# GpSimd out of the early barriers, with all edge scatters as one stream

## The chip, the cores and the metric

The kernel runs on one core of one Trainium2 chip. The metric is the device time of one execution in microseconds, lower is better. Before the change three runs took 6020.26, 6022.01 and 6064.12 us (median 6022.01).

## What is computed

Node features `x` (3125 x 256) pass through eight layers, each `x = x + layer(layernorm(x))`. Graph layers use the edge list `src`, `dst` (53125 edges after self loops, "graph 1"); the second layer also uses a list of its own of 32768 edges on 2048 nodes ("graph 2"). The first layer is the one around the change:

```python
H = l2_normalize_rows(x)
deg = segment_sum(ones_like(dst), dst, n)        # src, dst with self loops
dinv = rsqrt(maximum(deg, 1e-30))
z_local = segment_sum((H @ W_gcn)[src] * (dinv[src] * dinv[dst])[:, None], dst, n) + b_gcn
z_global = beta / n * (H @ (H.T @ H) @ W_V)
return l2_normalize_rows(relu(z_local + z_global))
```

The second layer weighs four experts per node by attention over graph 2.

## The kernel before

An edge list becomes a dense table of counts in HBM, one cell for a pair of nodes, and the aggregations of all later layers are matmuls with tiles of that table. Nodes come in 25 tiles of 128. A table is made in three steps: SyncE writes it with ones on the diagonal; a sorting network (`sort_edges`, L152, on VectorE with TensorE and ScalarE for the steps across partitions) brings equal edges together and yields cells and counts; then GpSimd writes the counts with indirect DMAs, 128 cells each (`Scatter.run`, L388, the DMA at L403): 416 for graph 1, 256 for graph 2.

`Scatter.run(pool, start, end, progress, in_flight)` issues scatters `start` to `end` of one list. They form groups of eight; before a group it waits until the group `in_flight` places earlier has landed, and with `progress` it raises a semaphore once for each landed group. Graph 1 runs with two groups in flight, graph 2 with one.

The program is a row of stages (`stage`, L53). In a stage each engine has its own instructions; then all five engines meet at a barrier, and the stage's semaphores are cleared and used again. So the scatters are dealt out by hand over the stages (`at`, `behind_sort` in `build`, L2293): graph 1's scatters 0 to 11 at the end of the first sort, then up to 22 beside the attention weights (`score_weights`), 38 beside the layer norm (`layernorm`, tag l0g_ln), 59 beside the Gram matrix H'H, 64 beside the degree stage ("dinv"), 84 and 104 beside the products with W and with the Gram matrix (`product_nm`, tags l0g_w and l0g_z), 216 beside the sort of graph 2's edges ("sort2"), and the last 200 beside the first aggregation. Graph 2's follow: 24 at the end of that stage, 12 in `add_unit_rows`, 12 in the next layer norm, 208 beside the experts (`experts_apart`).

The first aggregation (`aggregate_as_landed`, L959) works while the table fills. Edges are sorted by source tile, so tiles of the table are complete in order. There are 30 units: six slices of source tiles (5, 5, 5, 5, 3 and 2 tiles) times five groups of five destination tiles. SyncE loads a slice when the semaphore `landed_groups` has reached a number that the kernel computed from the edges. For each unit VectorE clamps the tiles (L1120), TensorE multiplies (L1065) and transposes the tiles for a mask (L1082, seven quads of four in a unit of five tiles), ScalarE reads the quads (L1041), VectorE takes the sums (L1093, L1098) and finishes the mask (L1104). GpSimd first makes three small constants there (L1012 to L1015).

Of the kernel before, what the change touches and what calls it, by code (L numbers as in the profile page):

```python
# [50 lines left out]

@contextmanager
# [327 lines left out]
class Scatter:  # L380
# [10 lines left out]
    def run(self, pool, start, end, progress=None, in_flight=1):  # L391
        if start == 0:
            pool.wait_ge(*self.clean)
        for j in range(start, end):
            k, i = divmod(j, self.window)
            if i == 0 and k >= in_flight:
                self.wait_group(pool, k - in_flight)
                if j == start and in_flight == 1 and k >= 2:
                    self.wait_group(pool, k - 2)
                if progress is not None:  # L400
                    pool.sem_inc(progress, k - in_flight + 1 if j == start else 1)
# [4 lines left out]
        if end == self.n:  # L406
            for k in range(2):
                pool.wait_ge(self.landed[k], 16 * sum(1 for j in range(self.n) if j // self.window % 2 == k))
            if progress is not None:
                pool.sem_inc(progress, in_flight)  # L410


def scatter_beside(block, beside):

    if beside is not None:
        @block.gpsimd
        def _(pool):
            scatter, start, end, *in_flight = beside
            scatter.run(pool, start, end, None, *in_flight)
# [99 lines left out]
def mask_and_degrees(nc, tag, table, nt, gt, far, ident, degree, beside=None):  # L519
# [4 lines left out]
    with Scope(nc, tag) as s:  # L524
# [5 lines left out]
        with stage(nc, tag, *[f"panel_in{u}" for u in range(gt)], *[f"mask_out{u}" for u in range(gt)],  # L530
# [3 lines left out]

            if beside is not None:
                @block.gpsimd
                def _(pool):
                    scatter, start, end = beside
                    scatter.run(pool, start, end)
# [72 lines left out]
def layernorm(nc, tag, c, x, xn, fm=None, unit=False, ahead=(), beside=None, blank=None):  # L612
# [3 lines left out]
    with Scope(nc, tag) as s:  # L616
# [5 lines left out]
        with stage(nc, tag, "stat", "agg", "eps", "root", "step", "done", "turned", "out", "blank_set") as (  # L622
                block, stat, agg, eps, root, step, done, turned, out, blank_set):
            if beside is not None:
                @block.gpsimd
                def _(pool):
                    scatter, start, end, *in_flight = beside
                    scatter.run(pool, start, end, None, *in_flight)

# [107 lines left out]
def product_nm(nc, tag, fm, w, width, store, beside=None):  # L737
# [3 lines left out]
    with Scope(nc, tag) as s:  # L741
        acc = s.ps("acc", [P, 8, 512])
        with stage(nc, tag, "done", "stored") as (block, done, stored):
# [15 lines left out]

            scatter_beside(block, beside)  # L760
# [198 lines left out]
def aggregate_as_landed(nc, tag, c, table, far, h, out, scale, filling, start, nexts):  # L959
# [13 lines left out]
    with Scope(nc, tag) as s:  # L973
# [4 lines left out]
        node = s.sb("node", [P, T])  # L978
        at_src = s.sb("at_src", [P, T, 2 * HEAVY], F32R)
        place = s.sb("place", [2 * HEAVY, cols])  # L980
        at_dst = s.sb("at_dst", [2 * HEAVY, cols], F32R)
        heavy = s.sb("heavy", [2 * HEAVY, 2 * D], F32R)
        unit = s.sb("unit", [P, 1])
# [3 lines left out]
        with stage(nc, tag, *[f"counts_in{u}" for u in range(n_ring)], "counts_set", "high_set", "low_set", "places_set",  # L987
                   "unit_set", "src_set", "dst_set", "heavy_sum", "heavy_set", "sums_ready", "half_out", "sums_free", "quad_ps",
                   "quad_read", "masked", "mask_out0", "mask_out1", "landed_groups") as (block, *sems):
            counts_in = sems[:n_ring]  # L990
            (counts_set, high_set, low_set, places_set, unit_set, src_set, dst_set, heavy_sum, heavy_set, sums_ready, half_out,
             sums_free, quad_ps, quad_read, masked, mask_out0, mask_out1, landed_groups) = sems[n_ring:]
# [17 lines left out]
            @block.gpsimd  # L1010
            def _(pool):
                pool.memset(unit[:], 1.0).then_inc(unit_set, 1)  # L1012
                pool.iota(node[:], pattern=[[P, T]], base=0, channel_multiplier=1,
                          allow_small_or_imprecise_dtypes=True).then_inc(places_set, 1)
                pool.iota(place[:], pattern=[[1, cols]], base=0, channel_multiplier=0,  # L1015
                          allow_small_or_imprecise_dtypes=True).then_inc(places_set, 1)
                filling.run(pool, start, filling.n, landed_groups, 2)
                scatter, first, last = nexts
                scatter.run(pool, first, last)

            @block.scalar
            def _(act):
# [11 lines left out]
                act.wait_ge(unit_set, 1)  # L1034
# [52 lines left out]
            def _(dve):  # L1087
# [18 lines left out]
                dve.wait_ge(places_set, 1)  # L1106
# [6 lines left out]
                dve.wait_ge(places_set, 2)  # L1113
# [631 lines left out]
def gat(nc, tag, c, fm, w_cols, heads, table, far, nt, out, eps, tail=None, bias=None,  # L1745
# [6 lines left out]
    with Scope(nc, tag) as s:  # L1752
# [19 lines left out]
        product_nm(nc, tag + "_h", fm, wx, w_cols + 2 * heads, store, beside_h)  # L1772
# [103 lines left out]
def experts(nc, tag, c, fm, x, gate, n_e, layers, last_w, last_bias, beside=None):  # L1876
# [6 lines left out]
    with Scope(nc, tag) as s:  # L1883
# [7 lines left out]
        with stage(nc, tag, "gate_in", "hid_ready", *[f"act{i}" for i in range(nl)], "y_ready", "y_free") as (  # L1891
# [39 lines left out]
            def _(pool):  # L1931
                for g in range(T // G1):
                    wait_y(pool, g, G1 - 1 - ny_all)
                    pool.tensor_copy(gate_c[:], gate_fm[:, g * chunk:(g + 1) * chunk]).then_inc(gate_in, 1)
                    if beside is not None:
                        scatter, start, end = beside
                        scatter.run(pool, *[start + (end - start) * (g + i) // (T // G1) for i in range(2)])
# [74 lines left out]
def experts_apart(nc, tag, fm, n_e, w1, b1, w2, b2, parts, besides):  # L2012
# [5 lines left out]
    with Scope(nc, tag) as s:  # L2018
# [4 lines left out]
        with stage(nc, tag, "hid_ps", "hid_ready", "y_ps", "y_read", "part_out0", "part_out1") as (  # L2023
                block, hid_ps, hid_ready, y_ps, y_read, part_out0, part_out1):
            part_out = [part_out0, part_out1]

            @block.gpsimd
            def _(pool):
                for scatter, start, end in besides:
                    scatter.run(pool, start, end)  # L2030
# [60 lines left out]
def add_parts(nc, tag, x, gate, parts, n_e, beside=None):  # L2091
# [4 lines left out]
    with Scope(nc, tag) as s:  # L2096
        ring = s.sb("ring", [P, n_ring, n_e, D])
        with stage(nc, tag, *[f"part_in{k}" for k in range(n_ring)], "added") as (block, *sems):
# [23 lines left out]
            scatter_beside(block, beside)  # L2122

# [9 lines left out]
def add_unit_rows(nc, tag, x, a, bias=None, beside=None):  # L2133
# [3 lines left out]
    with Scope(nc, tag) as s:  # L2137
        sq = s.sb("sq", [P, 2, D])
        ss = s.sb("ss", [P, T])
        with stage(nc, tag, "biased", "squared", "root", "step", "added") as (block, biased, squared, root, step, added):  # L2140
            scatter_beside(block, beside)

# [130 lines left out]
def score_weights(nc, small, a, beside):  # L2273

    with stage(nc, "wa", "step") as (block, step):
# [13 lines left out]

        scatter_beside(block, beside)  # L2290


def build(nc, a, out):  # L2293
# [7 lines left out]
    with Scope(nc, "all") as top:  # L2301
# [33 lines left out]
        c.back_landed = [top.cx.enter_context(nc.semaphore(f"back{b}_landed")) for b in range(2)]  # L2335
        small.landed = small_landed
        first = Scope(nc, "first")
# [5 lines left out]
        count1 = first.sb("count1", [P, order1.blocks, P])  # L2343
        scatter1 = Scatter(order1, table1, cell1, lambda b, p: count1[:, b, p:p + 1], landed[0], (table_set[0], 16 * T), 8)
        scatter2 = Scatter(order2, table2, cell2, lambda b, p: count2[:, b, p:p + 1], landed[1], (table_set[1], 16 * T2), 8)
        at = (12, 22, 38, 59, 64, 84, 104)
        behind_sort = 216
# [32 lines left out]
        with stage(nc, "start", "set", "signs_set", "pad", "xin", "ids_in", "eye", "clear", "groups_set", *counted, *order) as (  # L2380
# [5 lines left out]
            def _(pool):  # L2386
# [43 lines left out]
                pool.wait_ge(groups_set, 5)  # L2430
                pool.wait_ge(clear, 7)
                pool.wait_ge(sems[5], 2)
                scatter1.run(pool, 0, at[0], None, 2)

            @block.sync
            def _(sp):
# [15 lines left out]
                sp.wait_ge(xin, 16 * 7)  # L2452

# [11 lines left out]
        score_weights(nc, small, a, (scatter1, at[0], at[1], 2))  # L2465
        l0_gnn_start(nc, c, x, xt0, w0, gw, h0, z0, degree, dinv, scatter1, at[1:])
# [18 lines left out]
        l0_gnn(nc, c, x, h0, z0, bias0, table1, far1, dinv, (scatter1, behind_sort), scatter2)  # L2485
        first.__exit__(None, None, None)
        for name, part in PARTS:
            part(nc, c, a, x, (table1, far1, table2, far2), dinv, scatter2)
# [3 lines left out]
def l0_gnn_start(nc, c, x, xt, w, gw, h, z, degree, dinv, scatter, at):  # L2492


    layernorm(nc, "l0g_ln", c, x, h, xt, unit=True, beside=(scatter, at[0], at[1], 2))
    with Scope(nc, "l0gg") as q:
# [3 lines left out]
        with stage(nc, "l0g_gram", "gram_ps", "gram_sb", "gw_ps") as (block, gram_ps, gram_sb, gw_ps):  # L2500
# [20 lines left out]

            scatter_beside(block, (scatter, at[1], at[2], 2))
    with Scope(nc, "dinv") as q:
# [8 lines left out]
        with stage(nc, "dinv", "clamped", "root", "step", "listed") as (block, clamped, root, step, listed):  # L2532
# [33 lines left out]
            def _(pe):  # L2566
# [5 lines left out]

            scatter_beside(block, (scatter, at[2], at[3], 2))
    product_nm(nc, "l0g_w", xt, w[:, 0], D,
               lambda dve, t, ps: dve.tensor_scalar(h[:, t, :], ps, dinv[:, t:t + 1], None, ALU.mult),
               (scatter, at[3], at[4], 2))
    product_nm(nc, "l0g_z", xt, gw, D, lambda dve, t, ps: dve.tensor_scalar(z[:, t, :], ps, 0.1 / N, None, ALU.mult),
               (scatter, at[4], at[5], 2))


def l0_gnn(nc, c, x, h, z, bias, table, far, dinv, filling, scatter):
    aggregate_as_landed(nc, "l0g_agg", c, table, far, h, z, dinv, *filling, (scatter, 0, 24))
    add_unit_rows(nc, "l0g_end", x, z, bias, beside=(scatter, 24, 36))


def l0_ffn(nc, c, a, x, tables, dinv, scatters):
    hd, ne = 4, 4
    cells2 = scatters
    parts = nc.dram_tensor("l0f_parts", (P, T, ne, D), F32, kind="Internal").ap()
    with Scope(nc, "l0f") as s:  # L2590
# [3 lines left out]
        with Scope(nc, "l0fw") as q:  # L2594
# [10 lines left out]
                 (rows[:, 2], across(a["L0_ffn_ln_beta"], hd * ne))]],  # L2605
                beside=(cells2, 36, 48))
            settle(nc, "l0f_settle", c, 0)
            experts_apart(nc, "l0f_moe", xt, ne, w1, b1, w2, b2, parts, [(cells2, 48, cells2.n)])
# [56 lines left out]
def normal_input(nc, tag, c, x, xt, ahead=(), beside=None):  # L2665
# [765 lines left out]
```

## Time and profile before

| | us |
|---|---|
| median of three runs | 6022.01 |
| span of the profiled execution | 6013.7 |
| first stage with graph 1's sort | 0 to 215 |
| attention weights, layer norm, Gram, degrees, two products | 215 to 377 |
| sort of graph 2 | 377 to 566 |
| first aggregation | 566 to 1112 |
| its end and the next layer norm | 1112 to 1164 |
| experts of the second layer | from 1164 |

The span is that of one execution taken by the hardware profiler, from its first to its last instruction; each run's time holds some microseconds around it. Busy time leaves out waiting. A row of the timeline gives start, duration, engine, line, operation, output and input tile, count, and in brackets the idle time of the engine before it and what ended it; "issue" and "remote" are waits whose end the profile can't name. The clock of TensorE is given as a share of 2.4 GHz.

### The profile page before, as it was taken

The page shows a single profiled execution, that of the slowest core. Times are in us where ns is not written, and L with a number is a line of the kernel's source. Part 1 is how long each engine was busy: PE and PEld are TensorE (multiplying, and loading weights), DVE is VectorE, ACT ScalarE, POOL GpSimd, SP SyncE. Part 2 cuts the span into 40 slices and gives each one's busy share as a digit, 9 for nine tenths or more (in the row PEclk, how much of TensorE's full clock was granted, in tenths as well). Part 3 has the DMA queues.
Part 4 walks back from the last instruction along what each step waited for, and adds up shares of the span by engine and source line. Part 5 has one row for each costly group of instructions (what it writes and reads, how often), then busy time and mean ns, then how long its engine had stood idle before and what let it go on. Part 6 is the DMA issues. An engine that isn't in the chain of part 4 may idle for free. (4 is left out here: it accounts for less than half of the span.)

```text
span 6013.7 us, 59963 instructions
## 1 busy us (share of the span) xinstructions
PE 4319.0 (72%) x18528; PEld 2852.9 (47%) x18528; DVE 3275.9 (54%) x6398; ACT 2152.1 (36%) x4165; POOL 1217.9 (20%) x1470
## 2 busy tenths in 40 slices
PE   1332129699568496978999499899589397989567
PEld 1231027477411275766777222322377365756356
DVE  8533016611398756972112798897588445453513
ACT  5100003311378303542222388788366221021212
POOL 1365750365032001100000121211011110000042
PEclk9965559899678798998999699899699698999778
DMA  9101017311644383540000244444254333644176
GB/s 354 77 1 33 12 50 241 112 40 36 203 148 153 116 253 132 190 118 15 0 0 11 92 163 146 137 162 124 90 186 158 117 105 125 203 138 135 68 227 208
DMA packets 460072, 733.36 MB, mean 122 GB/s; under 512 B 114081, under 2 KB 258974, under 8 KB 453004
## 3 DMA queue, kind: packets, MB, share of 16 engines
q1 hardware_dynamic: 410012, 690.18, 35.0%
q0 software_dynamic: 30096, 19.30, 1.1%
q10 hardware_dynamic: 19680, 20.48, 1.0%
q8 instruction: 131, 2.15, 0.2%
q14 instruction: 153, 1.25, 0.1%
HBM read 587.26 MB, written 147.21 MB: 122 GB/s over the span
## 5 line engine op out<-in xcount | busy, mean ns | idle before, releaser
L1411 PE MATMUL l2g_a_agg_acc<-all_x,l2g_a_h 128*65 128x512 f32 (+1 forms) x1400 | 650.3, 590 | 23.9 <-ACT l2g_a_agg_flat L1436 21.1
L403 POOL DMA_INDIRECT table<-first_count,first_cell x416 | 411.0, 988 | 362.4 <-issue 313.8
L1509 DVE SCALAR_TENSOR_TENSOR all_x<-all_x,l2g_a_agg_counts 128x512 f32<-128x512 f32 (+1 forms) x700 | 404.6, 626 | 121.2 <-ACT all_x L1459 120.8
L1448 ACT ACTIVATE l2g_a_agg_z<-l2g_a_agg_z 128x512 f32<-128x512 f32 (+1 forms) x700 | 344.3, 538 | 145.0 <-PE l2g_a_agg_z L1391 120.7
L1459 ACT ACTIVATE all_x<-l2g_a_agg_z 128x512 f32<-128x512 f32 (+1 forms) x700 | 353.4, 567 | 0.5 <-PE l2g_a_agg_z L1400 0.5
L894 PE MATMUL l3g_agg_acc<-l3g_agg_halves,l3g_agg_exact 128*128 128x512 f32 x1250 | 304.2, 398 | 53.0 <-DVE l3g_agg_exact L947 48.1
L2003 DVE SCALAR_TENSOR_TENSOR all_x<-l1f_moe_py,l1f_gate,all_x 128x256 f32 x200 | 96.8, 484 | 439.8 <-PE l1f_moe_py L1960 439.8
L403 POOL DMA_INDIRECT table<-all_count,all_cell x256 | 255.7, 999 | 374.6 <-PEq L57 232.1
L1411 PEld LDWEIGHTS l2g_a_agg_acc<-all_x,l2g_a_h 128*65 128x65 f32 x1400 | 174.7, 148 | 285.6 <-issue 206.2
L1646 PE MATMUL l1g_gat_agg_acc<-l1g_gat_h,l1g_gat_agg_p 128*128 128x257 f32 x1250 | 283.9, 387 | 21.0 <-DVE l1g_gat_agg_p L1735 14.2
L1082 PE MATMUL l0g_agg_pt<-all_ident,l0g_agg_exact 128*128 128x128 f32 x625 | 105.7, 299 | 268.7 <-ACT l0g_agg_mask L1041 218.4
L1646 PE MATMUL l2g_b_agg_acc<-l2g_b_h,l2g_b_agg_p 128*128 128x257 f32 x1250 | 281.7, 385 | 19.6 <-DVE l2g_b_agg_p L1735 12.8
L894 PEld LDWEIGHTS l3g_agg_acc<-l3g_agg_halves,l3g_agg_exact 128*128 128x128 f32 x1250 | 237.3, 191 | 115.7 <-DVE l3g_agg_exact L947 48.7
L1987 ACT ACTIVATE l1f_moe_hid<-l1f_moe_ph,l1f_vec 128x640 f32<-128x640 f32 x160 | 141.5, 884 | 418.4 <-PE l1f_moe_ph L1974 418.4
L1646 PEld LDWEIGHTS l1g_gat_agg_acc<-l1g_gat_h,l1g_gat_agg_p 128*128 128x128 f32 x1250 | 237.9, 193 | 64.5 <-DVE l1g_gat_agg_p L1735 21.5
L1646 PEld LDWEIGHTS l2g_b_agg_acc<-l2g_b_h,l2g_b_agg_p 128*128 128x128 f32 x1250 | 236.2, 192 | 62.3 <-DVE l2g_b_agg_p L1735 20.1
L1041 ACT ACTIVATE l0g_agg_mask<-l0g_agg_pt,l0g_agg_unit 128x512 bf16<-128x512 f32 (+3 forms) x175 | 103.0, 639 | 426.8 <-remote 266.0
L1082 PEld LDWEIGHTS l0g_agg_pt<-all_ident,l0g_agg_exact 128*128 128x128 f32 x625 | 74.0, 148 | 302.7 <-ACT l0g_agg_mask L1041 246.1
L2088 DVE TENSOR_TENSOR l0f_moe_part<-l0f_moe_py,l0fw_b 128x256 f32<-128x256 f32 x100 | 42.5, 425 | 312.5 <-PE l0f_moe_py L2065 244.8
L947 DVE TENSOR_SCALAR l3g_agg_exact<-l3g_agg_counts 128x640 fp32r<-128x640 f32 x250 | 123.3, 493 | 147.3 <-PE l3g_agg_acc L894 142.2
L1974 PE MATMUL l1f_moe_ph<-l1f_xt,l1f_w 128*128 x640 | 184.4, 442 | 0.0
L1960 PE MATMUL l1f_moe_py<-l1f_w,l1f_moe_hid 128*128 128x256 f32 x800 | 179.7, 380 | 5.3 <-ACT l1f_moe_hid L1987 5.3
(796 smaller groups left out, 9290.0 us busy)
## 6 DMA issues: line engine op xcount, KB each, us to landing
l3g_agg_counts<-table SPq DMA_DIRECT2D x250, 320.0 KB
l2g_a_agg_counts<-table SPq DMA_DIRECT2D x300, 256.0 KB, 4.5
table<-counting_eye_rows SPq DMA_DIRECT2D x25, 1600.0 KB, 38.2
l0g_agg_counts<-table SPq DMA_DIRECT2D x125, 320.0 KB
l1g_agg_counts<-table SPq DMA_DIRECT2D x125, 320.0 KB
l2g_a_agg_mask<-far SPq DMA_DIRECT2D x50, 800.0 KB, 4.3
l1g_gat_agg_counts<-table SPq DMA_DIRECT2D x150, 256.0 KB, 4.0
l2g_b_agg_counts<-table SPq DMA_DIRECT2D x150, 256.0 KB, 3.8
```

Of the source, the lines that this page charges most:

```text
L403: pool.indirect_dma_start(self.table, bass.IndirectOffsetOnAxis(ap=self.cell[:, b, p:p + 1], axis=0), self.count(b, p), None, bounds_check ...
L894: last = pe.matmul(acc[:, to % n_banks, :], exact[:, i % n_exact, j * P:(j + 1) * P], halves[:, k, :], start=(k == 0), stop=False, skip_gr ...
L947: dve.tensor_scalar(exact[:, i % n_exact, :], counts[:, i % n_ring, :], WHOLE, None, ALU.min).then_inc(counts_set, 1)
L1082: last = pe.transpose(pt[:, at % 2, (piece - 4 * q) * P:(piece - 4 * q + 1) * P], exact[:, (block_at[u] + kk) % n_exact, j * P:(j + 1) * P ...
L1411: pe.matmul(to, rhs(t, r * per + h), p[:, u % n_p, 0:n], start=(t == 0), stop=(t == nt - 1), skip_group_check=True).then_inc(summed, 1)
L1448: act.activation(z[:, u % nz, 0:n], z[:, u % nz, 0:n], ACT.Relu, scale=1.0 - SLOPE).then_inc(bent, 1)
L1459: act.activation(p[:, u % n_p, 0:n], z[:, u % nz, 0:n], ACT.Exp).then_inc(exp_ready, 1)
L1509: dve.scalar_tensor_tensor(out=w, in0=w, scalar=1.0, in1=counts[:, b % n_counts, 0:n], op0=ALU.min, op1=ALU.mult).then_inc(weighted, 1)
L1646: last = pe.matmul(acc[:, j, 0:width], p[:, u % n_p, j * P:(j + 1) * P], rhs(t, 0), start=(t == 0), stop=(t == nt - 1), skip_group_check=True)
L1960: last = pe.matmul(py[:, ny % 4, 0:D], hid[-1][:, e % nh[-1], k, tt * P:(tt + 1) * P], last_w[:, e, k, :], start=(k == 0), stop=(k == k_la ...
L1974: last = pe.matmul(ph[:, nb % 2, j, 0:half], w[:, e, k, m * P:(m + 1) * P], rhs, start=(k == 0), stop=(k == kk - 1))
L1987: act.activation(hid[kind][:, e % nh[kind], m, :].rearrange("p (j n) -> p j n", j=2), ph[:, nb % 2, :, 0:half], func, bias=bias[:, e, m:m ...
```

## The change

A `Stretch` takes the place of the stages' own blocks and barriers from the start of the kernel to the end of the experts. In it stages share one block, every stage has semaphores of its own, and at a stage's end SyncE, TensorE, ScalarE and VectorE meet at a counter; GpSimd is not part of it. GpSimd's program in the stretch is then: the constants, all 416 scatters of graph 1 (two groups in flight, raising `landed_groups` throughout), a wait for graph 2's sort, all 256 scatters of graph 2 (one group in flight). The `beside` arguments that dealt out the scatters go. The three constants of the first aggregation are made in the first stage. SyncE waits for eight instead of no constants in the first stage, and for graph 1's cleared table in the second sort.

```diff
+class Stretch:
+    def __exit__(self, *a):
+        Stretch.now = None
+        self.cx.__exit__(*a)
+        if a[0] is None:
+            self.nc.all_engine_barrier(sems_to_clear=range(SEM0, SEM0 + self.used))
...
+    def meet(self):
+        self.meetings += 1
+        met, arrived = self.met, 4 * self.meetings
+        @self.block.sync
+        def _(sp):
+            sp.drain().then_inc(met, 1)
+            sp.wait_ge(met, arrived)
...
 def stage(nc, name, *names):
     with ExitStack() as cx:
+        if Stretch.now is not None:
+            yield (Stretch.now.block, *Stretch.now.semaphores(cx, name, names))
+            Stretch.now.meet()
+            return
...
-    def run(self, pool, start, end, progress=None, in_flight=1):
-        if start == 0:
-            pool.wait_ge(*self.clean)
-        for j in range(start, end):
+    def run(self, pool, progress=None, in_flight=1):
+        pool.wait_ge(*self.clean)
+        for j in range(self.n):
             k, i = divmod(j, self.window)
             if i == 0 and k >= in_flight:
                 self.wait_group(pool, k - in_flight)
...
-                pool.wait_ge(groups_set, 5)
-                pool.wait_ge(clear, 7)
+                pool.memset(c.unit[:], 1.0).then_inc(groups_set, 1)
...
                 pool.wait_ge(sems[5], 2)
-                scatter1.run(pool, 0, at[0], None, 2)
+                scatter1.run(pool, c.landed_groups, 2)
...
+                sp.wait_ge(groups_set, 8)
...
             @block.gpsimd
             def _(pool):
-                scatter1.run(pool, at[-1], behind_sort, None, 2)
+                pool.wait_ge(sems[5], 2)
+                scatter2.run(pool)
             @block.sync
             def _(sp):
+                sp.wait_ge(table_set[0], 16 * T)
                 sp.wait_ge(table_set[1], 16 * T2)
...
             experts_apart(nc, "l0f_moe", xt, ne, w1, b1, w2, b2, parts)
+        stretch.__exit__(None, None, None)
```

## Rows read from the trace of the kernel before

**Rows 1.** The page: span, and the costliest groups of instructions.
```profile
span 6013.7 us, 59963 instructions
...
L403 POOL DMA_INDIRECT table<-first_count,first_cell x416 | 411.0, 988 | 362.4 <-issue 313.8
```

**Rows 2.** Windows: stretch, length, busy (count) of PE PEld DVE ACT POOL, clock, DMA, GB/s.
```profile
231.00:261.00 30.00, 10.60 (x50) 10.18 (x50) 19.76 (x82) 8.08 (x15) 15.79 (x16) 0.90 0.01 1
261.00:297.00 36.00, 28.28 (x109) 21.86 (x108) 0.69 (x1) 0.67 (x2) 20.44 (x21) 0.83 0.02 1
297.00:307.00 10.00, 1.72 (x8) 1.11 (x6) 3.76 (x21) 0.23 (x1) 4.87 (x5) 0.50 0.01 1
307.00:344.00 37.00, 28.42 (x100) 22.38 (x100) 10.88 (x24) 0.00 (x0) 19.46 (x20) 0.78 0.02 1
344.00:377.00 33.00, 25.01 (x102) 19.58 (x100) 9.88 (x25) 0.00 (x0) 19.48 (x20) 0.91 0.02 1
377.00:566.00 189.00, 15.64 (x51) 10.33 (x52) 70.62 (x275) 5.39 (x14) 110.40 (x112) 0.50 0.01 1
566.00:1112.00 546.00, 268.93 (x1304) 198.84 (x1302) 209.14 (x487) 111.70 (x202) 222.98 (x227) 0.74 0.34 113
...
1164.00:1480.00 316.00, 315.04 (x1299) 248.18 (x1300) 36.37 (x86) 61.63 (x77) 202.51 (x208) 0.99 0.12 36
```

**Rows 3.** Timeline of GpSimd: first and last scatters of its streams.
```profile
198.11 1.19 POOL L403 DMA_INDIRECT table<-first_count,first_cell  x1 [171.38 <-issue]
...
378.88 0.97 POOL L403 DMA_INDIRECT table<-first_count,first_cell  x1 [7.47 <-SPq L57]
...
522.11 1.02 POOL L403 DMA_INDIRECT table<-first_count,first_cell  x1 [0.31 <-issue]
...
569.01 1.10 POOL L403 DMA_INDIRECT table<-first_count,first_cell  x1 [0.17 <-issue]
...
753.15 0.97 POOL L403 DMA_INDIRECT table<-first_count,first_cell  x1 [0.30 <-issue]
...
821.66 0.97 POOL L403 DMA_INDIRECT table<-first_count,first_cell  x1 [1.82 <-issue]
...
834.26 0.97 POOL L403 DMA_INDIRECT table<-first_count,first_cell  x1 [1.82 <-issue]
...
1177.60 0.97 POOL L403 DMA_INDIRECT table<-all_count,all_cell  x1 [1.96 <-DMA table<-all_count,all_cell]
...
1189.49 0.97 POOL L403 DMA_INDIRECT table<-all_count,all_cell  x1 [1.96 <-DMA table<-all_count,all_cell]
```

**Rows 4.** View by windows: slices of sort 2, the aggregation and the experts.
```profile
612.80:766.80 154.00, 16.57 (x55) 11.04 (x55) 7.90 (x18) 4.49 (x7) 114.14 (x117) 0.52 0.05 11
911.46:921.65 10.19, 9.39 (x51) 7.29 (x51) 7.02 (x17) 4.06 (x7) 0.00 (x0) 1.00 0.71 241
...
440.00:460.00 20.00, 1.23 (x4) 0.93 (x4) 3.47 (x14) 0.39 (x1) 15.43 (x16) 0.50 0.02 1
380.00:400.00 20.00, 1.22 (x4) 0.93 (x4) 17.19 (x70) 0.32 (x1) 15.33 (x15) 0.50 0.02 1
1177.60:1189.50 11.90, 11.90 (x50) 9.27 (x49) 0.85 (x2) 3.18 (x4) 7.80 (x9) 1.00 0.02 2
```

**Rows 5.** Timeline: TensorE and its weight loads (PEld), and VectorE in sort 2.
```profile
617.29 0.37 PE L1082 MATMUL l0g_agg_pt<-all_ident,l0g_agg_exact 128*128 128x128 f32 x1 [2.45 <-issue]
...
618.69 0.18 PEld L1082 LDWEIGHTS l0g_agg_pt<-all_ident,l0g_agg_exact 128*128 128x128 f32 x1 [1.93 <-issue]
...
620.08 0.37 PE L1082 MATMUL l0g_agg_pt<-all_ident,l0g_agg_exact 128*128 128x128 f32 x1 [2.42 <-issue]
...
533.18 0.29 DVE L249 TENSOR_TENSOR counting_x<-counting_x 128x128 f32<-128x128 f32 x1 [1.60 <-remote]
```

**Rows 6.** Timeline of VectorE: sums taken for the first and fourth unit.
```profile
586.35 2.05 DVE L1093 SCALAR_TENSOR_TENSOR first_z<-l0g_agg_acc,all_dinv,first_z 128x256 f32<-128x256 f32 x5
...
883.73 2.05 DVE L1093 SCALAR_TENSOR_TENSOR first_z<-l0g_agg_acc,all_dinv,first_z 128x256 f32<-128x256 f32 x5 [4.40 <-remote]
```

More of the change, by code:

```diff
@@ L49, with __init__, __enter__, semaphores @@
 SEM0 = 150
+class Stretch:
+    now = None
+    def __init__(self, nc):
+        self.nc, self.used, self.meetings, self.cx = nc, 0, 0, ExitStack()
+    def __enter__(self):
+        self.met = self.cx.enter_context(self.nc.semaphore("met", num=SEM0))
+        self.used = 1
+        self.block = self.cx.enter_context(self.nc.Block())
+        Stretch.now = self
+        return self
+    def __exit__(self, *a):
[3 more added lines that the diff above has]
+            self.nc.all_engine_barrier(sems_to_clear=range(SEM0, SEM0 + self.used))
+    def semaphores(self, cx, name, names):
+        sems = [cx.enter_context(self.nc.semaphore(f"{name}_{s}", num=SEM0 + self.used + i)) for i, s in enumerate(names)]
+        self.used += len(names)
+        return sems
+    def meet(self):
[5 more added lines that the diff above has]
+            sp.wait_ge(met, arrived)
+        @self.block.tensor
+        def _(pe):
+            pe.drain().then_inc(met, 1)
+            pe.wait_ge(met, arrived)
+        @self.block.scalar
+        def _(act):
+            act.drain().then_inc(met, 1)
+            act.wait_ge(met, arrived)
+        @self.block.vector
+        def _(dve):
+            dve.drain().then_inc(met, 1)
+            dve.wait_ge(met, arrived)
 @contextmanager
@@ L405, in run @@
                                     oob_is_err=False).then_inc(self.landed[k % 2], 16)
[L406 to L419, printed above, removed]
+        for k in range(2):
+            pool.wait_ge(self.landed[k], 16 * sum(1 for j in range(self.n) if j // self.window % 2 == k))
+        if progress is not None:
+            pool.sem_inc(progress, in_flight)
 class InDegrees:
@@ L516, in pe_sum, with mask_and_degrees @@
         last.then_inc(self.used[eng], 1)
-def mask_and_degrees(nc, tag, table, nt, gt, far, ident, degree, beside=None):
+def mask_and_degrees(nc, tag, table, nt, gt, far, ident, degree):
     n_pad = nt * P
@@ L533, in mask_and_degrees @@
             panel_free, turned_ps, copied, masked, summed = sems[2 * gt:]
[L535 to L539, printed above, removed]
             @block.sync
@@ L623, in layernorm @@
                 block, stat, agg, eps, root, step, done, turned, out, blank_set):
[L624 to L628, printed above, removed]
             if ahead:
@@ L956, in _, with aggregate_as_landed @@
                 take(ng - 1)
-def aggregate_as_landed(nc, tag, c, table, far, h, out, scale, filling, start, nexts):
+def aggregate_as_landed(nc, tag, c, table, far, h, out, scale, filling):
     n_pad = T * P
@@ L1008, in _ @@
                                      ).then_inc(counts_in[i % n_ring], 16)
[L1010 to L1019, printed above, removed]
             @block.scalar
@@ L2025, in experts_apart @@
             part_out = [part_out0, part_out1]
[L2027 to L2030, printed above, removed]
             @block.sync
@@ L2270, in fetch, with score_weights @@
         self.n = 16 * len(pairs)
-def score_weights(nc, small, a, beside):
+def score_weights(nc, small, a):
     with stage(nc, "wa", "step") as (block, step):
@@ L2483, in build, with l0_gnn_start @@
         early.__exit__(None, None, None)
[L2485 removed]
+        l0_gnn(nc, c, x, h0, z0, bias0, table1, far1, dinv, scatter1)
         first.__exit__(None, None, None)
         for name, part in PARTS:
[L2488 removed]
+            part(nc, c, a, x, (table1, far1, table2, far2), dinv, stretch)
         l3_ffn(nc, c, a, x, (table1, far1, table2, far2), dinv, scatter2, out)
[L2492 to L2495 removed]
+def l0_gnn_start(nc, c, x, xt, w, gw, h, z, degree, dinv, scatter):
+    layernorm(nc, "l0g_ln", c, x, h, xt, unit=True)
     with Scope(nc, "l0gg") as q:
@@ L2571, in _, with l0_gnn, l0_ffn @@
                           ).then_inc(listed, 1)
-            scatter_beside(block, (scatter, at[2], at[3], 2))
     product_nm(nc, "l0g_w", xt, w[:, 0], D,
[L2575 to L2586, printed above, removed]
+               lambda dve, t, ps: dve.tensor_scalar(h[:, t, :], ps, dinv[:, t:t + 1], None, ALU.mult))
+    product_nm(nc, "l0g_z", xt, gw, D, lambda dve, t, ps: dve.tensor_scalar(z[:, t, :], ps, 0.1 / N, None, ALU.mult))
+def l0_gnn(nc, c, x, h, z, bias, table, far, dinv, filling):
+    aggregate_as_landed(nc, "l0g_agg", c, table, far, h, z, dinv, filling)
+    add_unit_rows(nc, "l0g_end", x, z, bias)
+def l0_ffn(nc, c, a, x, tables, dinv, stretch):
     hd, ne = 4, 4
-    cells2 = scatters
     parts = nc.dram_tensor("l0f_parts", (P, T, ne, D), F32, kind="Internal").ap()
```

66 lines of the change are left out of this document (29 added, 37 removed).

## Prediction

> **What bounds the kernel now.** I read the page first, for size: the 416 scatters of graph 1 are 411 us of GpSimd time, and most of the idle time between them is "issue", that is, no wait that the profile shows [rows 1]. GpSimd is not the busiest engine, so the question is what it does to the stages beside it. The view by windows, one stage to a row, says that the early stages keep no engine full: sort 2 takes 189 us with 71 us of VectorE, the aggregation that runs while the table fills takes 546 us with 269 us of TensorE [rows 2]. The timeline of GpSimd shows no starving of the scatters either: 145 of them run from 569.0 to 753.2 at a pitch of 1.28 us (184.1 / 144), later eight take 12.6 us (821.7 to 834.3) [rows 3].
>
> The cause is seen in short slices of the same view [rows 4]. Sort 2 does the same kind of step all along; between 380 and 400, just after its stream of scatters began at 378.9, VectorE finishes 70 instructions in 20 us, between 440 and 460 only 14. That is 20 / 14 = 1.43 us for one. A unit of the aggregation (25 tiles) takes 154.0 us from 612.8 to 766.8 and 10.19 us once graph 1's scatters are over. The slow unit has 55 matmuls and 55 weight loads: 154.0 / 110 = 1.40 us each. Single instructions show that this is not one semaphore that comes late: a matmul, a weight load and the next matmul start 1.40 us apart, with no increment among them [rows 5]. So beside a long unbroken stream each engine finishes about one instruction in 1.4 us, whatever its size. The spell outlasts the stream: sort 2's last scatter is issued at 522.1, and at 533.2 VectorE still waits 1.6 us [rows 3, 5]. Where scatters of graph 2 go out with one group in flight, eight in 11.9 us, TensorE is busy for all 11.9 us of such a group [rows 3, 4]: that stream costs nothing. What bounds the early part is thus this spell, not the landing of the table. How the cores share what they wait for, the trace doesn't say.
>
> **What it costs today.** In the aggregation the first sums are taken at 586.4 and those of the fourth unit at 883.7 [rows 6]; at 10.2 us a unit the latter would be at 617, so 267 us of the 546 are the spell and an undisturbed aggregation takes 546 - 267 = 279 us. Sort 2 has 275 VectorE instructions [rows 2]; at 20 / 70 us each these are 79 us, and with 14 hops through TensorE and ScalarE of some 1.8 us (an estimate, from what is left of its fast stretches) 104 us instead of 189.
>
> **The change part by part.** (1) The stream. Today it is cut by seven barriers up to sort 2, after 5 to 21 scatters each; the stages there are slowed only in their last microseconds. After the change nothing cuts it: it begins at 198.1 as before and goes on for 416 scatters. Bounds for its end: all at 1.28 us, 198 + 415 x 1.28 = 729; all at 12.6 / 8 = 1.575 us, 852. I take what the aggregation's own stream did, 145 at 1.28 and the rest at 1.575: 198 + 186 + 427 = 811, and 14 us for the spell to run out (sort 2: 11; 145 x (1.40 - 1.28) = 17), so 825. The spell set in by 44 us in the aggregation (569.0 to 612.8); here that is 198 + 40 = 238, inside the layer norm.
>
> (2) What gets done in the spell. The stages move under it with all their instructions, and each is counted at 1.40 us on the engine that carries the chain [rows 2]. Layer norm: the statistics are over by 238; 25 aggregates, 9 small steps and 2 normalised tiles on VectorE, 36 x 1.4 = 50; then 50 transposes with their 50 weight loads, 140; it ends at 428. Gram: 109 + 108, 304 us, at 732. The degree stage: 21 on VectorE and 8 matmuls in one chain, 41 us, 773. Four-engine barriers on the way, some three instructions each, 15 us: 788. Then 37 us are left, 26 of the 200 of the product with W. So at 825 the kernel has done what it had done at about 312 before.
>
> (3) After the spell. Rest of that product 0.87 x 28.4 = 25, second product 25 and a barrier 2 (their TensorE time [rows 2]), sort 2 104, the aggregation 279, all tables landed: 825 + 25 + 27 + 104 + 279 = 1260. Before, this point is 1112. Loss: 148 us. The landing waits of the aggregation's loads, which the reordering serves, were no cost to begin with, so an earlier table buys nothing.
>
> (4) Graph 2's scatters start when sort 2 ends, about 980, and need 256 x 11.9 / 8 = 381 us: over at about 1360, soon after the experts begin (1260 + 52, as today 1112 to 1164). They were hidden beside the experts, which TensorE fills (315 of the 316 us shown [rows 2]), so moving them out gains nothing there. Beside the aggregation I price them at nothing, by the experts' slice [rows 4]; if that cover fails, see the last rival. The stages behind have no scatter and no other edit.
>
> (5) Barriers without GpSimd, the three constants made early, and SyncE's two added waits (on constants made before the first sort is over, and on the cleared table, without which graph 1's first scatter doesn't start): no row prices them one by one. A stage's barrier leaves gaps of some microseconds; a dozen stages give 0 to -20 us, and late waits on SyncE 0 to +5, where nothing but barriers follows them. Before 825 any gain is swallowed, since GpSimd sets the end of the spell. Taken as 0.
>
> The TensorE clock follows: in the slow slices the granted clock is 0.50 to 0.52, the level of 1.2 GHz, at full pace 1.00 [rows 4]; at 1.4 us an instruction it doesn't matter.
>
> A page speaks against this. The Trainium skill, "DMA: Bandwidth & Descriptors", section "Anatomy of one DMA — SWDGE (gpsimd) path", calls the semaphore write that ends a DMA "essentially free" and puts the fixed cost into completion latency, which nobody here waits for. By that, scatters in flight cost other engines nothing and the time would be the first rival's; the slices [rows 4] don't agree, with 1.40 us an instruction.
>
> Sum: the profiled execution spans 6013.7 [rows 1], 8.3 us under the median of the runs, so span and runs carry the same stages. 6013.7 + 148 is a span of 6162; as a run 6022 + 148 = **6170 us**.
>
> **The rivals.** First, the spell is not the stream's doing, or doesn't reach the early stages: the table is full at 729, sort 2 is over at about 460 and the aggregation only waits for landings, ending some 30 us after the last one, at 760 instead of 1112: 5670. For it: the stages before sort 2 run fast today. Against: there the stream is cut every 5 to 21 scatters, and their tails are slow too. Second, the spell is milder there, say 0.7 us an instruction: the 782 instructions up to the second product take 547 us, sort 2 starts at about 805 and ends near 915, the aggregation ends near 1194: +82, 6104. It breaks even at about 0.55 us, where sort 2 fits as well. For it: the pace falls gradually from the start of a stream. Against: two stages with different engines both settle at 1.4. Third, worse: graph 2's stream slows the aggregation. For 381 us it would pass some 2.5 units of 154 us and need 27 units of about 9 us behind: 980 + 381 + 250 = 1611, 351 behind the forecast: 6520. Against it stands the experts' slice with the same stream. That the change doesn't do what it says can hardly be: up to the experts GpSimd is left with no other work.
>
> **How the numbers follow.** Forecast 0.70, first rival 0.08, second 0.18, third 0.04. About 1% (60 us) is what a measurement of this kernel can tell from no change. Forecast and third are slower, of the second 0.13 slower, 0.04 within, 0.01 faster. Faster 0.09, same 0.04, slower 0.87. The forecast's own ends come from the spell's end, 729 + 14 or 852 + 17: 743 puts the end of the spell into the degree stage and 869 further into the product with W, about -55 and +40 around 6170. The range takes these and most of the second rival: 6085 to 6260.
>
> **What would show it.** Right: scatters without a break from 198 to about 810, the layer norm's transposes at 11.2 us for four, a Gram stage near 300 us, sort 2 near 105, an aggregation near 280 with every unit near 10.2, the experts still with TensorE full. Wrong: an aggregation that starts before 700, or stages beside the stream at their old lengths.

## The result, and the profile after

The kernel after the change takes 6122.99 us (median of four runs) against 6023.95 before: 1.0145 times the time, 95% interval 1.0113 to 1.0177. Slower was right, by less than forecast: 99 us by the medians and 82.8 by the spans of the two profiled executions, for 148. The latter are compared below; the execution profiled after the change is the fastest of its four, so some 16 us of the 99 have no trace behind them.

The page first (lines have moved: L403 is now L457). It has the same 416 scatters, with 0.98 instead of 0.99 us each, and less idle time between them than in [rows 1].

```profile
span 6096.5 us, 59815 instructions
...
L457 POOL DMA_INDIRECT table<-first_count,first_cell x416 | 406.6, 977 | 344.6 <-issue 171.8
```

The view by windows, one stage to a row (columns as in [rows 2]): layer norm, Gram, degrees, product with W, second product, sort 2, aggregation, experts.

```profile
240.00:391.00 151.00, 13.90 (x50) 8.87 (x50) 14.03 (x43) 7.62 (x14) 109.59 (x114) 1.00 0.02 1
393.00:601.00 208.00, 45.82 (x108) 27.94 (x108) 1.38 (x2) 0.00 (x0) 143.28 (x149) 0.56 0.02 1
601.00:622.00 21.00, 1.28 (x6) 1.11 (x6) 3.21 (x20) 0.23 (x1) 16.12 (x17) 0.50 0.02 1
622.00:788.00 166.00, 42.05 (x100) 27.19 (x100) 11.34 (x25) 0.00 (x0) 103.46 (x107) 0.53 0.02 1
788.00:811.00 23.00, 21.85 (x100) 18.92 (x100) 10.67 (x27) 0.00 (x0) 0.00 (x0) 1.00 0.00 1
811.00:911.00 100.00, 16.46 (x53) 10.75 (x53) 71.26 (x275) 6.73 (x19) 0.37 (x1) 0.52 0.00 0
911.00:1200.00 289.00, 253.99 (x1300) 189.24 (x1300) 208.16 (x488) 110.96 (x199) 183.68 (x166) 0.98 0.65 214
1248.00:1564.00 316.00, 315.90 (x1306) 249.16 (x1307) 36.76 (x87) 61.69 (x77) 59.91 (x62) 0.99 0.11 36
```

The reader sees two halves. Up to 788 every row with scatters of graph 1 is stretched: the product with W takes 166 us for 42 us of TensorE. Behind 788, without them, the second product of the same 100 matmuls takes 23, sort 2 100 instead of 189 and the aggregation 289 instead of 546 [rows 2], both with the same work. Graph 2's scatters (x166 in the aggregation's row) slow little or nothing there: 289 us, for 279 that the forecast gave an undisturbed aggregation.

Three timelines show the edge. First GpSimd: the last scatter of graph 1 and the first of graph 2.

```profile
198.02 1.34 POOL L457 DMA_INDIRECT table<-first_count,first_cell  x1 [170.51 <-DVE first_cell L403]
...
777.65 0.97 POOL L457 DMA_INDIRECT table<-first_count,first_cell  x1 [1.12 <-issue]
910.63 1.35 POOL L457 DMA_INDIRECT table<-all_count,all_cell  x1 [132.01 <-DVE all_cell L403]
```

VectorE, taking the tiles of the product with W:

```profile
661.48 0.48 DVE L2581 TENSOR_SCALAR first_h<-l0g_w_acc,all_dinv 128x256 f32<-128x256 f32 x1 [10.72 <-remote]
...
773.48 0.48 DVE L2581 TENSOR_SCALAR first_h<-l0g_w_acc,all_dinv 128x256 f32<-128x256 f32 x1 [10.72 <-issue]
781.88 3.62 DVE L2581 TENSOR_SCALAR first_h<-l0g_w_acc,all_dinv 128x256 f32<-128x256 f32 x9 [7.92 <-remote]
```

A tile is four matmuls and four weight loads, 8 x 1.40 = 11.2 us, exactly the distance of the takes; 4 us behind the last scatter, nine come at once. And TensorE at the start of the Gram stage:

```profile
393.15 10.12 PE L2515 MATMUL l0gg_pg<-first_h 128*128 128x256 f32 x35 [39.50 <-issue]
404.04 0.38 PE L2515 MATMUL l0gg_pg<-first_h 128*128 128x256 f32 x1 [0.77 <-issue]
406.84 0.38 PE L2515 MATMUL l0gg_pg<-first_h 128*128 128x256 f32 x1 [2.42 <-issue]
```

TensorE, which had started nothing for 39.5 us, starts 35 matmuls at full pace, and only then falls to one per 2.80 us (a matmul and its load, 1.40 each). The forecast had no such bursts. A start is not yet a result that another engine can use, though. At the end of the Gram stage (TensorE and VectorE, in order of time):

```profile
521.28 0.69 PE L2515 MATMUL l0gg_pg<-first_h 128*128 128x256 f32 x2 [0.52 <-issue]
577.48 0.69 DVE L2528 COPY l0gg_gram<-l0gg_pg 128x512 f32<-128x512 f32 x1 [276.67 <-remote]
578.23 3.78 PE L2521 MATMUL l0gg_pg<-early_w,l0gg_gram 128*128 128x256 f32 x8 [56.26 <-DVE l0gg_gram L2528]
599.88 0.69 DVE L2530 COPY early_gw<-l0gg_pg 128x512 f32<-128x512 f32 x1 [21.71 <-remote]
```

The last of the stage's first 100 matmuls starts by 522, and VectorE goes on 55 us later. Then eight matmuls with their loads start at once, after 56 us in which TensorE started nothing, and still VectorE goes on only 22.4 us behind its own step before: 16 x 1.40, no burst. So it is in the product with W, of which TensorE starts 36 matmuls at once at 622.5; VectorE takes the first two tiles at the slow pace already:

```profile
628.58 0.48 DVE L2581 TENSOR_SCALAR first_h<-l0g_w_acc,all_dinv 128x256 f32<-128x256 f32 x1 [8.75 <-issue]
639.78 0.48 DVE L2581 TENSOR_SCALAR first_h<-l0g_w_acc,all_dinv 128x256 f32<-128x256 f32 x1 [10.72 <-remote]
```

### The profile page after: what moved, and what is told of

Same layout as the page of the kernel before. It is cut to its first block and busy times, and to the rows that moved or that the text cites. A ratio compares the mean times of both kernels' runs of the same rounds, so it can differ in the third digit from the quotient of the medians.

```text
span 6096.5 us, 59815 instructions
## 1 busy us (share of the span) xinstructions
PE 4330.7 (71%) x18528; PEld 2850.4 (47%) x18528; DVE 3279.8 (54%) x6398; ACT 2153.5 (35%) x4165; POOL 1235.2 (20%) x1470
## 5 line engine op out<-in xcount | busy, mean ns | idle before, releaser
L457 POOL DMA_INDIRECT table<-first_count,first_cell x416 | 406.6, 977 | 344.6 <-issue 171.8
L457 POOL DMA_INDIRECT table<-all_count,all_cell x256 | 275.9, 1078 | 285.6 <-DVE all_cell L403 132.0
L1985 PE MATMUL l1f_moe_ph<-l1f_moe_hid,l1f_w 128*128 128x320 f32 x640 | 179.3, 433 | 5.3 <-ACT l1f_moe_hid L1998 5.3
L1523 DVE SCALAR_TENSOR_TENSOR l0f_gat_agg_p<-l0f_gat_agg_p,l0f_gat_agg_counts 128x512 f32<-128x512 f32 x256 | 162.7, 685 | 34.5 <-ACT l0f_gat_agg_p L1473 34.4
L1490 DVE CUSTOM_DVE_ANT_0 l2g_a_agg_junk<-l2g_xt,l2g_a_agg_mask 128x3200 bf16<-128x3200 f32 x50 | 174.3, 3487 | 7.0 <-DMA l2g_a_agg_mask<-far 5.7
```

What stands on the lines that cost most here:

```text
L1490: dve.tensor_tensor_reduce(junk[:], es_rows(h), mask[:, k % n_mask, :], 1.0, -3e38, ALU.add, ALU.max, smax[:, h, t:t + 1]).then_inc(seen, 1)
L1523: dve.scalar_tensor_tensor(out=w, in0=w, scalar=1.0, in1=counts[:, b % n_counts, 0:n], op0=ALU.min, op1=ALU.mult).then_inc(weighted, 1)
L1985: last = pe.matmul(ph[:, nb % 2, j, 0:half], w[:, e, k, m * P:(m + 1) * P], rhs, start=(k == 0), stop=(k == kk - 1))
```

## The experiments

The theory to test: engines are slowed while scatters go out faster than one in about 1.40 us, and for as long as their number x 1.40 us. 415 pitches from 198.0 to 777.7 are 1.397 us each in the mean. The edits of e1, e2, e3, e5, e6, e7, e8, e10 and e11 are made to the kernel after the change, that of e4 to the one before. A ratio is to the runs before on the same chip.

**e1, one group in flight.**

```diff
-                scatter1.run(pool, c.landed_groups, 2)
+                scatter1.run(pool, c.landed_groups, 1)
```

> The kernel after the change, with one group of eight scatters of graph 1 in flight instead of two. Theory (pace): engines are slowed only while scatters are issued faster than about one in 1.40 us, the mean pitch of every stream beside which they were slow (415 pitches from 198.0 to 777.7); eight in 11.9 us, 1.49 us each, stay below it. Then there is no slow spell: the stream runs from 198 to about 198 + 416 x 1.49 = 818, sort 2 is over near 460, the aggregation waits for the table only and ends near 850 instead of 1200, a span of some 5750. Rival (program): the missing barriers or the common block slow the engines, not the scatters: no change, 6100 to 6125, with layer norm transposes still at 11.2 us for four.

Measured: 5817.22 us, ratio 0.9634 (0.9609 to 0.9658). The spell is gone; windows in the layer norm and behind it:

```profile
240.00:270.00 30.00, 25.34 (x127) 22.24 (x126) 4.94 (x16) 5.98 (x12) 19.50 (x20) 0.94 0.02 1
270.00:300.00 30.00, 24.52 (x106) 20.56 (x105) 13.24 (x41) 0.23 (x1) 19.51 (x21) 0.89 0.02 1
```

TensorE does 233 matmuls there beside 41 scatters. The missing barriers are therefore not the cause. The miss is in the stream's end: beside the aggregation's loads its group waits for landings lengthen (17 of 2.1 us each before 449, 29 of 2.75 us behind), which is part of why the last scatter goes out at 867.4 instead of 818, and the aggregation, which waits for the table now, takes its last sums at 904.7 (before: 1109.7, after: 1194.9).

**e2, groups of four.**

```diff
-        scatter1 = Scatter(order1, ..., landed[0], (table_set[0], 16 * T), 8)
+        scatter1 = Scatter(order1, ..., landed[0], (table_set[0], 16 * T), 4)
```

> The kernel after the change, with groups of four scatters instead of eight and two groups in flight: at most eight are outstanding, as in the one-group stream that slowed nothing, but they can still be issued at 1.28 us. Theory (pace): the spell stays, product W at 11.2 us a tile, 6080 to 6140. Rival (depth): what counts is that more than eight are outstanding: no spell, about 5700 to 5760.

Measured: 6106.73 us, ratio 1.0113 (1.0093 to 1.0133). The spell stays, with scatters from 198.0 to 778.4, so eight outstanding at 1.28 us slow as sixteen do. The takes of the product with W are not so even here (7.8 and 9.8 us apart instead of 11.2), but the aggregation's last sums come no earlier, at 1207.8 (after: 1194.9).

**e3, a pause behind each scatter**, a memset of 192 columns on GpSimd.

```diff
+            if pause is not None:
+                pool.wait_ge(pause[1], max(j - 1, 0))
+                pool.memset(pause[0][:, j % 2], 0.0).then_inc(pause[1], 1)
```

> The kernel after the change, two groups of eight in flight as there, but with a small memset on GpSimd behind each scatter of graph 1, to stretch the pitch from 1.28 to about 1.50 us. Theory (pace): no spell, the stream ends near 198 + 416 x 1.50 = 822, 5740 to 5770. Rival (depth): up to sixteen are outstanding as before, so the spell stays and the time is 6100 or more.

Measured: 5848.21 us, ratio 0.9724 (0.9663 to 0.9785). Neither theory: the memset (0.28 us) falls in part into the 0.30 us that GpSimd was idle between scatters anyway, the pitch beside idle engines is 1.409 (eight from 429.91 to 441.19), and the early stages are slowed in part. From 300 to 400 TensorE does 106 matmuls and 106 loads, one instruction in 0.47 us:

```profile
300.00:400.00 100.00, 43.53 (x106) 26.23 (x106) 6.95 (x27) 0.23 (x1) 87.31 (x142) 0.57 0.02 1
```

**e4, the kernel before with one group in flight**, at the nine places that say two (one shown).

```diff
-                filling.run(pool, start, filling.n, landed_groups, 2)
+                filling.run(pool, start, filling.n, landed_groups, 1)
```

> The kernel before the change, with one group of graph 1's scatters in flight instead of two in all its stages. Theory (pace): sort 2 is not slowed but waits for its 112 scatters at 1.49 us, 167 us instead of 189; the aggregation waits for its 200, about 298 + 15 us instead of 546: about 5765, near the one-group version of the kernel after. Rival (program): the slow stages of the kernel before have another cause, and it stays near 6020.

Measured: 5842.53 us, ratio 0.9673 (0.965 to 0.9696), last sums at 922.9. In sort 2 VectorE now finishes 58 instructions between 430 and 450, where it had 14 between 440 and 460 [rows 4], so the slow stages of the kernel before had the same cause. The 5765 expected were missed as in e1: the last scatter goes out at 886.5. Beside e1 this would price the rest of the change (no barriers, one uncut stream) without the spell at 5817 for 5843, some 25 us gained; the intervals overlap, so the gain isn't shown.

**e5, 64 cells a scatter.**

```diff
-            pool.indirect_dma_start(self.table, bass.IndirectOffsetOnAxis(ap=self.cell[:, b, p:p + 1], axis=0),
-                                    self.count(b, p), None, ...
+            pool.indirect_dma_start(self.table, bass.IndirectOffsetOnAxis(ap=self.cell[0:self.lanes, b, p:p + 1], axis=0),
+                                    self.count(b, p)[0:self.lanes], None, ...
```

> The kernel after the change, each scatter of graph 1 with 64 cells instead of 128, still 416 of them and two groups in flight; half of graph 1's counts are left out of the table. Theory (pace of descriptors: what a scatter takes up goes with its cells): 64 cells need some 0.70 us of the 1.28 between two, nothing backs up, no spell; the stream ends near 198 + 416 x 1.28 = 730 and the time is near 5670. Rival (pace of scatters): each still takes 1.40 us whatever its cells, the spell stays, near 6100.

Measured: 6125.9 us in one run. The spell is unchanged, tiles of the product with W again 11.20 apart (680.06 and 691.26): it goes by scatters, not by cells. It doesn't follow that the size of a scatter is out as a cause: GpSimd's queue shows as many packets as after the change, 30096. In e7 below, with 208 scatters fewer, it shows 6656 fewer, 32 for each, so a scatter is 32 packets with 64 cells as with 128, and no run has scatters of fewer. The row of the queue in e5, then in e7:

```profile
q0 software_dynamic: 30096, 19.21, 1.1%
...
q0 software_dynamic: 23440, 19.18, 1.1%
```

**e6, groups of thirteen, one in flight.**

```diff
-        scatter1 = Scatter(order1, ..., landed[0], (table_set[0], 16 * T), 8)
+        scatter1 = Scatter(order1, ..., landed[0], (table_set[0], 16 * T), 13)
...
-                scatter1.run(pool, c.landed_groups, 2)
+                scatter1.run(pool, c.landed_groups, 1)
```

> The kernel after the change, one group in flight, but groups of thirteen scatters instead of eight: 13 x 1.28 and one landing wait of about 2 us give a pitch of 1.43 in the early stages, just above 1.40. Theory (pace, with a sharp limit at 1.40): no spell, and the table is full some 20 us earlier than with groups of eight, 5785 to 5800. Rival (gradual limit): as in the paused version, whose scatters went out at 1.41 to 1.45 and beside which stages were slowed to about 0.5 us an instruction, the early stages lose what the stream gains, 5810 to 5850.

Measured: 5981.47 us, ratio 0.989 (0.9837 to 0.9943): slower than either expected. Each thirteen take 18.29 us, a pitch of 1.407, and TensorE does 95 matmuls and 94 loads in the 100 us from 300. First GpSimd, then the window:

```profile
382.40 0.97 POOL L457 DMA_INDIRECT table<-first_count,first_cell  x1 [2.01 <-DMA table<-first_count,first_cell]
...
400.69 0.97 POOL L457 DMA_INDIRECT table<-first_count,first_cell  x1 [2.01 <-DMA table<-first_count,first_cell]
```

```profile
300.00:400.00 100.00, 36.75 (x95) 24.22 (x94) 10.28 (x34) 0.23 (x1) 68.83 (x71) 0.55 0.02 1
```

So near 1.40 the slowing is partial. The pitch of 1.43 that was worked out beforehand was too high, and even so too near the limit.

**e7, half the stream.**

```diff
-        for j in range(self.n):
+        n = n or self.n
+        for j in range(n):
...
-            pool.sem_inc(progress, in_flight)
+            pool.sem_inc(progress, in_flight + (self.n - n) // self.window)
...
-                scatter1.run(pool, c.landed_groups, 2)
+                scatter1.run(pool, c.landed_groups, 2, 208)
```

> The kernel after the change with only the first 208 of graph 1's 416 scatters, two groups in flight; half of graph 1's counts are left out of the table, and the landing count is raised to its end when they have landed. Theory (the spell is as long as its scatters x 1.40 us): it ends near 198 + 208 x 1.40 = 489 and some 15 us; from there, in the Gram stage, all runs at full pace: about 20 of Gram, 20 degrees, 28 and 23 products, 100 sort 2, 285 aggregation, the latter over near 980 instead of 1200: near 5880. Rival (the spell has its own course once begun): it stays past 700, 6050 or more.

Measured: 5856.67 us in one run, last sums at 944.6. The timeline of TensorE in the Gram stage shows the end of the spell at 489.39, for 489 expected and without the 15 us that I allowed behind it:

```profile
485.19 0.59 PE L2516 MATMUL l0gg_pg<-first_h 128*128 128x256 f32 x1 [1.52 <-issue]
487.98 0.59 PE L2516 MATMUL l0gg_pg<-first_h 128*128 128x256 f32 x1 [2.21 <-issue]
489.39 9.40 PE L2516 MATMUL l0gg_pg<-first_h 128*128 128x256 f32 x33 [0.82 <-issue]
```

**e8, graph 2 with two groups in flight.**

```diff
-                scatter2.run(pool)
+                scatter2.run(pool, None, 2)
```

> The kernel after the change, with graph 2's stream also two groups in flight instead of one, so that it runs beside the first aggregation at 1.28 us. Theory (pace): a second spell of 256 x 1.40 = 358 us from 911 to about 1285, in which the aggregation does some 75 us worth of its work; the aggregation ends 280 later, near 1480, 6380. Rival (the early stages alone are touchy, for their small work or their common block): nothing changes beside the aggregation, near 6100.

Measured: 6410.8 us in one run, last sums at 1501.6 (1480 expected). The aggregation, which graph 2's slower stream left alone, now has a spell of its own, to 1267 (909.8 + 256 x 1.40 = 1268). The window of the spell, then TensorE at its end:

```profile
911.00:1270.00 359.00, 57.80 (x197) 37.48 (x197) 33.29 (x80) 19.81 (x42) 251.15 (x256) 0.54 0.09 26
```

```profile
1248.96 1.12 PE L1098 MATMUL l0g_agg_pt<-all_ident,l0g_agg_exact 128*128 128x128 f32 x4 [9.38 <-ACT l0g_agg_mask L1057]
...
1260.15 1.11 PE L1098 MATMUL l0g_agg_pt<-all_ident,l0g_agg_exact 128*128 128x128 f32 x4 [10.07 <-ACT l0g_agg_mask L1057]
...
1267.27 7.62 PE L1081 MATMUL l0g_agg_acc<-l0g_agg_halves,l0g_agg_exact 128*128 128x512 f32 x25
```

The scatters themselves were all issued by 1241.7, 1.30 apart: the slowing outlasts its stream when the stream ran ahead of it, here by 26 us.

**e10 and e11, longer pauses** of 320 and 256 columns; as e3, with one buffer instead of two (e11 shown).

```diff
+                pool.wait_ge(pause[1], j)
+                pool.memset(pause[0][:], 0.0).then_inc(pause[1], 1)
...
+        pause = (first.sb("pause", [P, 256]), top.cx.enter_context(nc.semaphore("paused")))
```

> The kernel after the change with the pause behind each scatter of graph 1 made longer: a memset of 320 columns, some 0.37 us by the memset of 192 (0.27), of 128 (0.20) and of 256 (0.30), two groups of eight in flight. The pitch beside idle engines should go from 1.409 to about 1.51, which is that of the one-group stream, and stay there when table loads make landings late. Theory (pace): no spell at all, sort 2 over near 425, the stream ends at 198 + 416 x 1.52 = 830 and the aggregation some 35 us behind it: 865 instead of 905, 5770. Rival (the extra GpSimd instruction is what kept the paused version slow, or sixteen outstanding are): early stages still at some 0.5 us an instruction, 5830 or more.

> The same with a memset of 256 columns, some 0.30 to 0.32 us: a pitch of about 1.46 beside idle engines. Theory (pace, gradual above 1.40): early stages between those of the paused version (1.41) and full pace, the stream ends near 198 + 416 x 1.47 = 810, so 5750 to 5800 according to how much of the slowing is left. Rival as for the longer pause: 5830 or more.

Measured: e10 5826.24 us, ratio 0.9664 (0.9631 to 0.9698); e11 5808.19 us, ratio 0.9622 (0.9589 to 0.9654). In e11, with two groups of eight in flight and a GpSimd instruction more per scatter, all runs at full pace. GpSimd, and the window of the layer norm:

```profile
270.13 0.97 POOL L457 DMA_INDIRECT table<-first_count,first_cell  x1 [0.17 <-issue]
271.10 0.33 POOL L462 MEMSET first_pause<- 128x256 f32 x1
271.59 0.97 POOL L457 DMA_INDIRECT table<-first_count,first_cell  x1 [0.17 <-issue]
```

```profile
240.00:270.00 30.00, 27.62 (x138) 22.94 (x137) 6.29 (x16) 5.77 (x11) 26.65 (x42) 1.00 0.02 1
```

A pitch of 1.46 frees the engines, where 1.409 did not (e3, the same program but for the memset and its buffer). How many may be in flight is thus out as a cause (eight slow in e2, sixteen don't here), and so is the extra instruction. The whole product with W shows the same: from its first take to its last it lasts 159 us after the change, 127 in e3, 121 in e6, and 22 to 23 in e1, e10 and e11. The sizes were too hopeful: beside the table loads the mean pitch grew, and the last scatter went out at 845.0 (e11) and 871.1 (e10) instead of 810 and 830. Why scatters are slower there wasn't settled. e11 and e1 can't be told apart by their intervals; both are faster than the kernel before and the kernel after.

## Why the prediction was right, and by how much off

**Cause and sign: right.** The uncut stream of graph 1 slows each stage beside it, by its pace. e1 and e11 take the slowing away by the pace alone, e4 shows the same cause in the kernel before, and e8 makes it where it wasn't. First rival (not the stream's doing): refuted for this pace, though its outcome, an aggregation that waits only for the table, is what e1 looks like. Third rival: graph 2's stream at one group in flight cost the aggregation some 7 us if any (below); at two it would have come true, as e8 shows.

**The step that failed first: the end of the spell**, 811 + 14 = 825. I carried on at the 1.575 us of eight scatters late in the aggregation's stream [rows 3] and added a tail of 14. Both paces, 1.28 and 1.575, are parts of one mean: the aggregation's own 200 scatters, from 569.0 [rows 3] to 844.8, are 1.386 apart. The right term is start + scatters x 1.40: 198 + 416 x 1.40 = 780, seen between the takes at 773.5 and 781.9. e7 (489) and e8 (1268) bore it out at two other lengths, with the number worked out beforehand; the 15 us that both expectations still added behind it weren't there. Worth 43 us of the miss.

**The second: every instruction at 1.40 us.** The pace was right where an engine has steady work (11.2 us for the four matmuls and loads of a tile, 2.80 a matmul of Gram), but a part of the first stages escaped it. Of Gram's first 200 instructions some 70 started before the slowing held: 130 x 1.40 = 182 us, measured 184 to VectorE's signal (393.15 to 577.48); the other 16 paid in full, 22.4 us; the stage took 208 us for my 304. The 70 are read off this one stage, where e2, e5, e7 and e8 have them too (35 or 36 matmuls), and are no rule for every engine that has waited: by the two views above TensorE's later waits gained it nothing. What decides it wasn't found. The layer norm ended at 391 for 428, since TensorE did its first 32 transposes while VectorE still normalised, and the degree stage, in which VectorE ran its 20 instructions at full pace around one wait of 14.8 us for TensorE, took 21 us for 41. So the product with W began at 622 instead of 788, and at the end of the spell 14 of its 25 tiles were taken instead of an eighth of its instructions done, and nine more lay ready; its rest took 6 us instead of 25. That an error of 166 us in this start cost only 19 is luck: the product takes 166 us in the spell, and the spell ended within it. The second rival, a milder pace throughout, came near in time (6104) by the wrong road: where the pace holds it isn't milder, but not every instruction meets it.

**After the spell: right.** Second product and barrier 23 us (27), sort 2 100 (104), aggregation 284 to its last sums. By the same mark the forecast has 277 (1109.7 - 566 - 267), so the aggregation took 7 us more; whether graph 2's scatters cost these isn't shown. The miss adds up: -43 for the spell's end, -19 for the product's rest, -8 for the second product and sort 2, +7 for the aggregation, -63 of 148, leaves 85. The last sums come 85.2 us later than before (1194.9 for 1109.7), and the spans differ by 82.8, so the stages behind, priced at nothing, differ by some 2 us.

**The clock** followed as said and decided nothing: 0.53 to 0.56 (the 1.2 GHz level) in the slow rows of Gram and the product with W, 1.00 in the second product. In the layer norm it was 1.00 at the same slow pace (transposes from 297.64, 308.86 and 320.06, 11.2 for four), and sort 2 ran at full pace at 0.52, so it wasn't the cause.

**What stays open** is which shared thing takes 1.40 us per scatter. Cells don't set it (e5); the 32 packets of a scatter may, since no run changes them. The Trainium skill, "DMA: Bandwidth & Descriptors", section "Anatomy of one DMA — SWDGE (gpsimd) path", calls the semaphore write that ends a DMA essentially free; no run here times that write by itself. A scatter as a whole does cost the other engines something: e7 leaves 208 out and its spell is over 293 us sooner (782 less 489), 1.41 us for each, in whatever part of the scatter it lies. The Trainium skill, "NOTIFIC — the notification-queue block", section "7.1 Overflow: three behaviours, one of which stalls the engine", describes a path that can hold an engine when records back up; completions that come in steps of 1.40 would look like that, but each execution here was one with a profile's records. So none tells this path from another shared queue, and none shows whether the spell is there at all when nothing is recorded.

## What to carry to other kernels

A stream of DMAs issued by one engine can slow others (here TensorE and VectorE) without any wait that the profile names: look for single small instructions at an even spacing (here 1.40 us) and compare it with the mean pitch of the transfers beside them. Pace such a stream just above that spacing (1.46 us was free, 1.41 was not), by landing waits or a small filler, before thinking about where to put it. Cutting a stream into pieces, as the barriers did by accident, bounds the harm; joining the pieces is safe only once the pace is. All this holds for executions that a profiler recorded, as every one here was; time the kernel without records before you rebuild it for this.

## What was not expected of the hardware

The edge is sharp: between pitches of 1.41 and 1.46 us the engines go from about 0.5 us an instruction to full pace, and at 1.28 they are at 1.40. Scatters with half the cells, which are as many packets, take up as much as whole ones (6126 us against 6123). And TensorE's starts can run some 35 matmuls ahead of what VectorE may use: the last matmul of Gram's first part begins by 522, VectorE gets its signal at 577.5. Under such a slowing the consumer's row tells the pace, not the row of starts.
